# Second scattering of a two-layer graph kernel: VectorE compares TensorE's spread keys in PSUM, without ScalarE's copy of them in SBUF

## What was changed

The tile `sources`, its copy on ScalarE and the semaphore `sources_copied` go away. VectorE's four comparisons wait for the transposes and read `ps_pick` in PSUM. The transposes of group i wait for the comparisons of group i-2, no longer for the copy.

```diff
-        sources = sb(st, [P, BANKS, GROUP])
-        sources_copied = sem("sources_copied")
                 def spread(i, slot, turn):
                     pe.wait_ge(loaded[slot], 16 * (turn + 1))
-                    wait(pe, sources_copied, i - 1)
+                    wait(pe, pick_ready, i - 1)
                 def keep_tags(i, slot, turn):
                     act.wait_ge(loaded[slot], 16 * (turn + 1))
-                    act.wait_ge(sources_spread, i + 1)
-                    wait(act, pick_ready, i - BANKS + 1)
-                    nc.scalar.activation(sources[:, slot % BANKS, :], ps_pick[slot % 2][:, :],
-                                         ACT.Copy).then_inc(sources_copied, 1)
                     wait(act, scattered[slot], 64 * turn)
                 def choose(i, slot, turn):
-                    dve.wait_ge(sources_copied, i + 1)
+                    dve.wait_ge(sources_spread, i + 1)
                     wait(dve, feat_ready, i - 1)
                     for t in range(R):
-                        last = v.tensor_scalar(pick[:, slot % 2, t, :], sources[:, slot % BANKS, :], row1[:, t:t + 1],
+                        last = v.tensor_scalar(pick[:, slot % 2, t, :], ps_pick[slot % 2][:, :], row1[:, t:t + 1],
                                                None, ALU.is_equal)
```

## The computation

```python
def _L1_gnn_ref(x, edge_index, edge_types, W, attn):   # cut
    x_rel = jnp.einsum('ni,rio->rno', x, W).reshape(R, N, H, D)
    src_feat = x_rel[edge_types, src]
    dst_feat = x_rel[edge_types, dst]
    alpha = jnp.sum(jnp.concatenate([src_feat, dst_feat], -1) * attn[edge_types], axis=-1)
    alpha = jnp.where(alpha > 0, alpha, NEG_SLOPE * alpha)
    # softmax of alpha in each (type, dst), then
    msg = (src_feat * w[..., None]).reshape(E, H * D)
    return jax.ops.segment_sum(msg, dst, num_segments=N)
```

## Baseline

| what | value |
|---|---|
| time, median of 3 runs | 9437.68 us (9428.78 to 9481.34) |
| profiled execution: its own time, its span | 9426.63 us, 9425.0 us |
| second scattering: first and last indirect DMA of line 1623 | 6147.9 us, 8333.2 us |
| 7200 to 8200 us: busy TensorE, VectorE, ScalarE, GpSimd | 816.31, 391.17, 228.52, 768.47 us |
| the same 1000 us: granted TensorE clock, DMA share | 1.00, 0.21 |
| ScalarE's wait at line 1666 for a scatter of 12 groups before, 6200 to 8200 us | 1480.0 us in 366 waits |
| ScalarE's copy from PSUM, line 1663, 6240 to 8200 us | 375 of 589 ns mean |

### Its profile

One profiled execution on the slowest core, in us unless ns is written; L12 is line 12 of the kernel. 1 busy time (PEld: TensorE's weight loads), 2 busy tenths in 40 slices (PEclk: granted clock), 3 DMA queues, 4 the chain that ended last, 5 costly groups with the idle time before them and its releaser, 6 DMA issues. The chain is left out here.

```text
span 9425.0 us, 234319 instructions
## 1 busy us (share of the span) xinstructions
PE 7485.0 (79%) x63593; PEld 6723.2 (71%) x63594; DVE 6313.6 (67%) x10418; ACT 3108.7 (33%) x9848; POOL 6542.5 (69%) x6176
## 2 busy tenths in 40 slices
PE   6989999999979999999950377698888888810776
PEld 4669999999978888888850366597777777710665
DVE  9989999999955555555549799543333333308999
ACT  0127777777743333333313100222222222202000
POOL 1127777777777777777743799677777777771776
PEclk8889999999989999999975799999999999955999
DMA  6843333333348888888880577222222222290777
GB/s 185 251 139 102 102 103 104 105 105 104 105 127 220 220 220 219 220 219 220 219 194 26 171 201 202 54 56 58 58 58 58 58 58 58 58 57 20 191 186 181
DMA packets 1997810, 1247.20 MB, mean 132 GB/s; under 512 B 916310, under 2 KB 1805483, under 8 KB 1996688
## 3 DMA queue, kind: packets, MB, share of 16 engines
q1 hardware_dynamic: 1184258, 528.87, 23.0%
q0 software_dynamic: 218688, 558.73, 19.4%
q10 hardware_dynamic: 594766, 158.39, 7.6%
HBM read 741.67 MB, written 507.05 MB: 132 GB/s over the span
## 5 line engine op out<-in xcount | busy, mean ns | idle before, releaser
L1623 POOL DMA_INDIRECT by_dst<-sb x1660 | 1680.9, 1013 | 545.2 <-issue 505.4
L707 POOL DMA_INDIRECT by_src<-sb x1612 | 1606.6, 997 | 553.6 <-issue 467.5
L925 POOL DMA_INDIRECT sb<-kv_table,sb x1660 | 1569.8, 946 | 522.3 <-issue 460.5
L1649 PE MATMUL ps<-sb 128*128 x13280 | 1601.3, 279 | 364.2 <-ACT sb L1671 363.6
L1649 PEld LDWEIGHTS ps<-sb 128*128 128x128 f32 x13280 | 1526.2, 190 | 453.4 <-issue 453.4
L1360 PE MATMUL ps<-sb 128*128 128x128 f32 x7216 | 1028.9, 286 | 572.2 <-DVE sb L1338 270.2
L1360 PEld LDWEIGHTS ps<-sb 128*128 128x128 f32 x7216 | 879.1, 192 | 721.9 <-POOL sb L1323 334.1
L1323 POOL TENSOR_TENSOR sb<-sb 128x512 f32<-128x512 f32 x902 | 1189.9, 1341 | 205.8 <-DMA sb<-by_dst 166.2
L802 PE MATMUL ps<-sb 128*128 128x49 f32 (+1 forms) x6448 | 1264.7, 311 | 0.0
L1338 DVE SCALAR_TENSOR_TENSOR sb<-sb 128x512 f32<-128x512 f32 x902 | 1218.6, 1351 | 0.1
L986 DVE TENSOR_TENSOR sb<-sb,ps 128x1024 f32<-128x1024 f32 x415 | 506.9, 1222 | 998.0 <-DMA sb<-kv_table,sb 979.5
(11 more groups left out here) (235 smaller groups left out, 14048.2 us busy)
## 6 DMA issues: line engine op xcount, KB each, us to landing
sb<-values SPq DMA_DIRECT2D x451, 256.0 KB, 3.1
sb<-by_dst SPq DMA_DIRECT2D x451, 256.0 KB, 3.4
by_src<-sb POOLq DMA_DIRECT2D x83, 1360.0 KB
sb<-by_src SPq DMA_DIRECT2D x415, 272.0 KB
values<-sb ACTq DMA_DIRECT2D x415, 256.0 KB
sb<-in_edge_attr SPq DMA_DIRECT2D x381, 256.0 KB
sb<-kv_table,sb POOLq DMA_INDIRECT x1660
by_dst<-sb POOLq DMA_INDIRECT x1660
```

The source lines that it names most:

```text
L707: pool.indirect_dma_start(by_src[:, :], bass.IndirectOffsetOnAxis(ap=index[:, slot, j:j + 1], axis=0), rows[:, slot, j, :], None, bounds_c ...
L925: pool.indirect_dma_start(kv[:, slot, j, :], None, kv_table[:, :], bass.IndirectOffsetOnAxis(ap=target[:, slot, j:j + 1], axis=0)).then_in ...
L1623: pool.indirect_dma_start(by_dst[:, :], bass.IndirectOffsetOnAxis(ap=index[:, slot, j:j + 1], axis=0), rows[:, slot, j, :], None, bounds_c ...
L1649: last = nc.tensor.matmul(ps_feat[slot % 2][:, j, 0:FEAT], pick[:, slot % 2, t, j * P:(j + 1) * P], features[:, bass.ds(w[j], 1), t, :].re ...
```

## Timing with the edit

Faster: a run takes 0.66% less time than it did.

| what | before | after |
|---|---|---|
| median time | 9437.68 us | 9389.13 us |
| ratio, 95% interval | | 0.9934 [0.9917, 0.9951] |
| profiled execution: its own time, its span | 9426.63, 9425.0 us | 9373.18, 9371.5 us |
| second scattering: first and last indirect DMA | 6147.9, 8333.2 us | 6159.8, 8281.0 us |
| the time between these two | 2185.3 us | 2121.2 us |

The median is of nine runs of each kernel; one disturbed run of the changed kernel, at 16298.02 us, is among its nine but not in the ratio. The profiled span fell by 53.5 us. The second scattering gave 64.1 us, the part behind it 1.3 us, and the part ahead of it, which the change does not touch, took 11.9 us more.

The account below looks back on a forecast made before the run. The prediction took GpSimd's indirect DMAs to bound the second scattering. Of 68 us of excess DMA time it counted on about 65 us, 0.7% of the time, as the gain, giving 9372 us, range 9352 to 9425 us.

Parts of the forecast that it names:

- What bounds the stage: Second scattering: GpSimd bounds it, its 1660 indirect DMAs 1680.9 us busy, 505.4 of 545.2 us idle being plain issue.
- ScalarE's copy is off the path: Second scattering: ScalarE's copy, which goes away, is not on the path that sets the end; no gain from it.
- The size: Second scattering's indirect DMAs: excess of mean over median, 1660 x (1013 - 972) ns = 68 us, about 65 us counted on.
- The price of PSUM: VectorE's comparisons: 745 ns from PSUM against 483 ns, four at most 3.0 us a group, against a 5.2 us period.
- The step that was too wide: Second scattering: a VectorE instruction with both operands in SBUF holds up GpSimd's; comparisons reading PSUM should remove 68 us.
- The way to the other side: Second scattering: PSUM comparisons still write SBUF, last 1.5 times as long, delay grows from 68 to 105 us; about 9475 us.

## Afterwards

### Why the prediction was right, and where its reading was too wide

The main cause: in the second scattering GpSimd's 1660 indirect DMAs set the pace, and VectorE's comparisons in their fast form, 483 ns for 128x512 from SBUF to SBUF, held them up. From PSUM the same comparison takes 744 ns and leaves GpSimd alone. The mean DMA fell from 1013 to 974 ns, 64.6 us of busy time over the stage, and the time from first to last DMA fell by 64.1 us.

- **What bounds the stage.** The prediction said that GpSimd does, since its idle time was only short issue gaps. That held. After the change the gaps are the same, 503.1 us in all against 505.4 us. VectorE is busier by 435.7 us with no loss. Ten DMAs waited for another engine, 46.3 us in all, and 43.6 us of that is the wait ahead of the first.
- **ScalarE's copy is off the path.** That held, and was shown from both sides. With the copy kept and only the operand moved to PSUM the kernel took 0.9936 of the time before. With the copy gone and the comparisons still from SBUF it took 1.0034.
- **The size.** The prediction took the mean less the median of the DMAs over the stage, 1660 x 41 ns = 68 us, and counted on 65 us. The stage gave 64.1 us. The small difference lies in the floor: the DMAs settled at a median of 974 ns, where the median had been 972 ns. The ratio, 0.9934, is 62 us of 9437.68 us. The median fell by only 48.6 us, to 9389.13 us against a forecast of 9372 us. The scatter of the executions, told in the last section, is of the size of that gap.
- **The price of PSUM.** The prediction took the price from line 980, a comparison from PSUM in the first layer, 745 ns; 744 ns was measured. Four take 2.73 us back to back, inside the 3.0 us allowed. Two slips of the prediction bear on nothing: the period of a group, 2185.3 us over 415, is 5.3 us and not 5.2 us, and the DMA right after the four comparisons took 0.98 us, where the 0.97 us it read are of the one behind it.
- **The step that was too wide.** The prediction's reading was that a VectorE instruction with both operands in SBUF holds up GpSimd. With the comparisons from SBUF to SBUF, but in a form that also sums into an accumulator (743 ns), the DMAs stayed at 970 to 987 ns and the kernel took 0.9938 of the time before. So the fast form does it, not the operands' place as such. PSUM helped because from there the comparison took 744 ns and was not in the fast form. The forecast came out right since in this change the two go together; that the wider reading did no harm to it is luck.
- **The way to the other side.** The prediction feared that comparisons from PSUM, 1.5 times as long, would raise the delay to 105 us because they still write SBUF. Their writes showed no cost: the longest DMA was 991 ns. The fear that a longer run of comparisons costs more is justified for the fast form only. Making the fast comparisons twice took the kernel to 1.0208 of its time, with an excess of 261 us.

How long one hold lasts can be read from the single instructions. In the kernel before, 408 of the 1660 DMAs took more than 1.05 us, and 404 of these ended 0.12 to 0.13 us after a comparison had ended. With the fast comparisons made twice it was 799 of 815. So a DMA is held to the end of one comparison and not to the end of the run of four. With the doubled comparisons the second DMA of a group took 1.27 or 1.67 us, 0.40 us apart, which is the time from one comparison to the next. VectorE is held up in turn. In the kernel with the copy gone and the comparisons from SBUF, 334 comparisons took 0.65 to 0.72 us instead of 0.48 us, and each of them ended 0.25 to 0.26 us after a DMA had ended. Most of that kernel's long DMAs (364 of 415) ended 0.44 to 0.46 us after a comparison and not 0.12 us; why is open.

The Trainium skill, page "SBUF — State Buffer", section "Who interferes with whom", says that `tensor_scalar` can enter a mode in which it uses a second port pair shared with GpSimd, except in the form that writes out its accumulator, and that an instruction with at most one SBUF input outside such a mode does not contend. By that rule both slow comparisons leave GpSimd alone and the fast one does not; the traces agree, with maxima of 991 and 987 ns against 1312 ns. The page also says that whoever issues first has the shared pair for the whole instruction and that the other "fully blocks". The traces agree for each single comparison (404 of 408 long DMAs ended 0.12 to 0.13 us behind one), but not for the run of four as a whole: the DMA under a run of 1.68 us took 1.12 us instead of 0.97 us.

### What to carry to other kernels

Where GpSimd issues indirect DMAs back to back and bounds a stage, compare the mean of one with its median and its maximum. A tail there, one instruction in four at 1.1 to 1.2 us, can be the hold of another engine and is worth mean less median, times the count. Then try a form of VectorE's large operations that is slower but leaves GpSimd alone, if VectorE has the time; a PSUM source and an accumulator output did it here, and 435.7 us more of VectorE's work bought 64 us. Removing the copy itself bought nothing. A tail alone is not enough: in the first scattering of the kernel before, the DMAs of line 707 have a mean of 997 ns and a median of 972 ns too, but TensorE was busy for 992 of the 1000 us from 1000 to 2000 us there, and whether the tail costs anything was not tried.

### What the runs showed of the hardware that was not expected

Two things. The first is how the delay depends on the length and place of the fast run. A run of 1.68 us made one DMA of a group 0.14 to 0.15 us longer when it began 0.29 us ahead of it, and 0.04 us longer when it began 0.40 us ahead. A run that began 0.12 us after the start of the DMA ahead made the next one 0.21 us longer (1.18 us). A double run of about 3.3 us lengthened two, by 0.14 to 0.17 us and by 0.30 or 0.70 us; these last two differ by the 0.40 us from one comparison to the next. Which part of the DMA's issue is blocked was not tried.

The second is where the scatter between executions comes from. The first DMA of the stage came at 6147.9 us in the kernel before, at 6159.8 us in the changed one and at 6178.6 us in the one with the copy gone and the comparisons from SBUF. All the work ahead of it is the same in the three. The part from 5960 to 6120 us is the nodes' projections on TensorE. The busy time of TensorE there, in stretches (us, busy and count, granted clock, DMA share, GB/s), for the kernel before:

```profile
5960.00:6000.00 40.00, 28.47 (x104) 0.70 0.09 23
6000.00:6040.00 40.00, 25.41 (x121) 1.00 0.03 2
6040.00:6080.00 40.00, 25.50 (x120) 1.00 0.03 3
```

and for the kernel with the copy gone and the comparisons from SBUF:

```profile
5960.00:6000.00 40.00, 30.51 (x98) 0.55 0.08 23
6000.00:6040.00 40.00, 30.66 (x80) 0.50 0.03 2
6040.00:6080.00 40.00, 29.07 (x90) 0.63 0.03 2
```

TensorE had the full granted clock (1.00) from 5900 to 5960 us in both and came down behind it. In the second kernel it stayed at the lower level, 1.2 GHz, through all of 6000 to 6040 us and into the next stretch, and did 80 and 90 matmuls where the first did 121 and 120. From its first to its last matmul of line 1468 this part took 154.1 us in the first kernel and 181.5 us in the second, 27.4 of the 30.7 us by which the stage began later. In the changed kernel it took 157.6 us, only 3.5 of its 11.9 us; 6.4 us of these were there at the end of the first layer's gathers (last one at 4847.4 us against 4841.0 us), and where they come from is not shown.

The times of whole executions go with TensorE's mean granted clock too. Of the kernel before, measured beside the experiments, five executions at 0.933 or 0.934 took 9423.5 to 9429.0 us and three at 0.929 to 0.931 took 9444.8 to 9456.3 us. Of the changed kernel, two at 0.933 took 9367.6 and 9373.2 us and five at 0.928 to 0.930 took 9388.2 to 9401.7 us. The median of the changed kernel is one of the latter, which fits its lying above the forecast. At an equal clock (0.929, 0.930 and 0.934) the kernel with the copy gone and the comparisons from SBUF took 21 to 23 us more than the kernel before, about what its stage took more (21.0 us), though its median lies 49.5 us higher. The same text ahead of the stage thus costs up to 31 us more or less in different executions, against an effect of 64 us. The span from the first to the last DMA of the changed stage is therefore a sharper measure than the total. It was 2185.3 us before; 2121.2, 2117.7 and 2117.6 us in the three kernels whose comparisons are slow; 2206.3 us with the copy gone and the comparisons from SBUF; and 2378.3 us with the fast comparisons made twice.
